# Layer 2's second pass with its weights in PSUM, three banks of sums and shorter unread products; setup's scales moved forward

**Trace summary.** The page is one execution under the profiler, slowest core; times in us unless marked ns, Lnnn a source line. Parts: engine busy times, 40 slices in busy tenths (PEclk is TensorE's granted clock), DMA queues, the critical chain, the costliest instruction groups (busy, mean ns, idle before and its releaser), DMA issues.

```text
span 2398.3 us, 46928 instructions
## 1 busy us (share of the span) xinstructions
PE 2085.7 (87%) x11098; PEld 1631.5 (68%) x11098; DVE 1442.4 (60%) x5846; ACT 1308.3 (55%) x5137; POOL 1186.7 (49%) x1244
## 2 busy tenths in 40 slices
PE   4788788887487778888799999999899999999998
PEld 3456555565244444454378888888799999999997
DVE  7788777778377767666256576657533444333443
ACT  4677777776345545544256575657654444434443
POOL 4777777750577777774577777776120000000000
PEclk9997777779678878778899798969999999999999
DMA  3232333345545555553444444444720100000002
GB/s 107 66 87 75 104 104 105 104 125 170 151 125 142 138 135 139 139 138 100 111 108 106 117 116 107 117 114 111 303 96 16 31 28 28 20 16 20 28 28 67
DMA packets 195201, 236.35 MB, mean 99 GB/s; under 512 B 65616, under 2 KB 155214, under 8 KB 194798
## 3 DMA queue, kind: packets, MB, share of 16 engines
q0 software_dynamic: 50176, 131.74, 21.2%
q1 hardware_dynamic: 138964, 98.67, 13.7%
q10 hardware_dynamic: 5786, 2.88, 0.4%
HBM read 186.94 MB, written 46.19 MB: 97 GB/s over the span
## 4 chain that ended last, share of the span: by engine, by line
PE 54%; issue 3%; DVE 2%; POOL 1%; DMA 1%; ACT 0%; SPq 0%; DVEq 0%; ACTq 0%
PE banks L3214 11%; PE banks L3210 11%; PE banks L2276 7%; PE banks L2332 4%; PE banks L1916 4%; PE banks L3216 4%; PE banks L2820 2%; PE banks L2333 2%; PE banks L2335 2%; POOL arena L234 1%; PE banks L3240 1%; DMA arena<-gat_table,arena 1%; PE banks L1918 1%; PE banks L2298 0%; PE banks L2308 0%
## 5 line engine op out<-in xcount | busy, mean ns | idle before, releaser
L3210 PE MATMUL banks<-counts,u_parts 128*128 128x448 f32 x1323 | 488.8, 369 | 3.1 <-DVE u_parts L3347 3.1
L3214 PE MATMUL banks<-counts_even,u_parts 128*128 128x448 f32 x1323 | 485.7, 367 | 0.0
L234 POOL DMA_INDIRECT arena<-value_table,arena x392 | 378.1, 965 | 210.3 <-DMA ed_table<-arena 91.1
L234 POOL DMA_INDIRECT arena<-gat_table,arena x392 | 398.5, 1017 | 159.1 <-issue 89.6
L234 POOL DMA_INDIRECT arena<-h_table,arena x392 | 380.2, 970 | 140.7 <-issue 93.9
L3398 DVE CAST counts_even<-counts 128x448 fp32r<-128x448 bf16 x450 | 163.1, 391 | 317.5 <-PE banks L3214 288.6
L1916 PE MATMUL banks<-arena 128*128 128x265 f32 x784 | 310.6, 509 | 3.8 <-DVE arena L1799 2.7
L3210 PEld LDWEIGHTS banks<-counts,u_parts 128*128 128x128 f32 x1323 | 249.1, 188 | 24.5 <-ACT arena L2837 3.3
L3214 PEld LDWEIGHTS banks<-counts_even,u_parts 128*128 128x128 f32 x1323 | 249.2, 188 | 21.6 <-DVE counts_even L3398 0.3
L929 PEld LDWEIGHTS banks<-arena 128*128 128x128 f32 x784 | 173.5, 253 | 123.6 <-issue 116.2
L3320 ACT ACTIVATE counts_even<-counts 128x896 fp32r<-128x896 bf16 x123 | 117.4, 955 | 207.2 <-PE banks L3214 194.8
(11 more groups left out here) (326 smaller groups left out, 4369.6 us busy)
## 6 DMA issues: line engine op xcount, KB each, us to landing
arena<-ed_table SPq DMA_DIRECT2D x784, 0.5 KB
arena<-turned_rows SPq DMA_DIRECT2D x27, 448.0 KB, 3.2
adj_rows<-arena SPq DMA_DIRECT2D x5, 2400.0 KB, 10.1
counts<-adj_rows SPq DMA_DIRECT2D x1, 7200.0 KB
sums_rows<-arena SPq DMA_DIRECT2D x49, 132.5 KB
adj_rows<-arena SPq DMA_DIRECT2D x4, 1600.0 KB, 8.6
arena<-h_table,arena POOLq DMA_INDIRECT x392
arena<-value_table,arena POOLq DMA_INDIRECT x392
```

The costliest lines, as they stand in the source:

```text
L234: return e.indirect_dma_start(into, None, table, bass.IndirectOffsetOnAxis(ap=index.bitcast(U32), axis=0))
L3210: e.matmul(banks[:, 2 * r, 0:HALFW], weight, C_odd[:, w0:w0 + HALFW], start=start, stop=stop)
L3214: x = e.matmul(banks[:, 2 * r + 1, 0:HALFW], weight, tile(n), start=start, stop=stop)
```

**Timings so far.**

| | before |
|---|---|
| median of three runs | 2404.31 us (2397.61 to 2406.9) |
| profiled execution | 2400.02 us, span 2398.3 us |
| TensorE busy | 2085.7 us (87%) |
| VectorE busy | 1442.4 us (60%) |
| ScalarE busy | 1308.3 us (55%) |
| GpSimd busy | 1186.7 us (49%) |
| mean granted clock of TensorE | 0.885 |
| products that sum the second pass run | 1191.3 to 1702.3 us |

**Task.**

```python
edge_index = jnp.stack([src, dst])
h = jnp.maximum(_layernorm(x, axis=-1), 0.0)
x = x + _L0_gnn_ref(h, src, dst, edge_weight, ...)      # weighted sums over edges
h = jnp.maximum(_layernorm(x, axis=-1), 0.0)
x = x + _L1_gnn_ref(h, edge_index, ...)                 # means over edges, two products
h = jnp.maximum(_layernorm(x, axis=-1), 0.0)
x = x + _L2_gnn_ref(h, edge_index, edge_weight, ...)    # attention and a GCN, two layers each
h = jnp.maximum(_layernorm(x, axis=-1), 0.0)
x = x + _L3_gnn_ref(h, edge_index, ...)                 # nine steps of diffusion
```

```python
def _gat_layer(x, src, dst, W, a_src, a_dst, concat):
    for h in range(W.shape[0]):
        Wh = x @ W[h]
        e = leaky_relu((Wh @ a_src[h])[src] + (Wh @ a_dst[h])[dst], 0.2)
        att = _seg_softmax(e, dst, n)
        outs.append(segment_sum(att[:, None] * Wh[src], dst))
    ...
def _rel_gcn_layer(x, src, dst, w, W):
    norm = w / maximum(segment_sum(w, dst)[dst], 1e-16)
    return relu(segment_sum(norm[:, None] * (x @ W)[src], dst))
```

**Change tried.** The nine weights of a batch's edges are copied by ScalarE into PSUM bank 1 (`weights_copied`), and `spread` reads them there; the copy waits until the products of the batch before have been made. Bank 1 was the fourth bank of sums, so three remain, and sums are stored six chunks behind TensorE, not seven. The unread product after a chunk has 256 columns from the first block of nodes on, where it had 512; before that both are run, as before. `split` waits with VectorE's own counter in place of two semaphores. In setup, the scales of each part of the normalization are computed right after its variances are, ahead of the conversion of the edge lists that they stood behind.

```diff
                 norm.variances(e, 0)
+                norm.scales(e, 0)
+                norm.variances(e, 1)
                 e.wait_ge(edges_s, 48)
                 e.tensor_copy(sf, raw["s"]).then_inc(rel_made, 1)
-                norm.scales(e, 0)
-                norm.variances(e, 1)
+                norm.scales(e, 1)
+                norm.variances(e, 2)
                 e.wait_ge(edges_d, 48)
                 do(e.tensor_copy(df, raw["d"]))
-                norm.scales(e, 1)
-                norm.variances(e, 2)
+                norm.scales(e, 2)
...
                 for j, (v, o, t, n) in enumerate(turns):
-                    if j == T:
-                        norm.scales(e, 2)
...
-            NBK = 4
-            bank_of = lambda c: (4, 5, 6, 1)[c // PER % NBK]
+            NBK, LAG_OUT = 3, 6
+            weights_near = banks[:, 1, 0:BC * (H + 1)].rearrange("p (c h) -> p c h", h=H + 1)
+            bank_of = lambda c: (4, 5, 6)[c // PER % NBK]
...
                 def spread(c):
-                    e.wait_ge(e2_a, nb0 + b + 1)
-                    e.wait_ge(e2_less, nb0 + b + 1)
+                    e.wait_ge(e2_near, b + 1)
...
                     e.tensor_tensor(S[c % RS], OH[b % RO][:, j, :].unsqueeze(1).broadcast_to([P, H + 1, WIN + 1]),
-                                    A[k3][:, j, :].unsqueeze(2).broadcast_to([P, H + 1, WIN + 1]), ALU.mult).then_inc(e2_spread, 1)
+                                    weights_near[:, j, :].unsqueeze(2).broadcast_to([P, H + 1, WIN + 1]), ALU.mult).then_inc(e2_spread, 1)
...
                             sums(c)
-                            busy(512, *(() if p >= min(nodes.begins) else (256,)))
+                            busy(*((256,) if p >= min(nodes.begins) else (512, 256)))
...
+                def weights_copied(b):
+                    if b:
+                        e.wait_ge(e2_spread, nc0 + BC * b)
+                    e.wait_ge(e2_a, nb0 + b + 1)
+                    e.wait_ge(e2_less, nb0 + b + 1)
+                    e.activation(weights_near, A[b % R3], ACT.Copy).then_inc(e2_near, 1)
...
                     for q in range(SLOTS):
+                        if q == 1 and 3 <= p < NBATCH + 3:
+                            weights_copied(p - 3)
...
-                            if c >= 7:
-                                store(c - 7)
+                            if c >= LAG_OUT:
+                                store(c - LAG_OUT)
```

More of the change, by code:

```diff
@@ L1552, in build @@
         e2_windows = sem("e2_windows")
+        e2_near = sem("e2_near")
         of_windows = [sem(f"e2_windows{k}") for k in range(3)]
         e2_next, e2_masks = sem("e2_next"), sem("e2_masks")
-        e2_hi, e2_rest, e2_mid, e2_split = (sem(f"e2_{k}") for k in ("hi", "rest", "mid", "split"))
+        e2_hi, e2_split = sem("e2_hi"), sem("e2_split")
         SLOTS, AFTER, LEAD, PER = 10, 11, 2, 3
@@ L2224, in split @@
                         e.wait_ge(e2_split, b)
[L2225 to L2228, removed]
+                    rest = dve_own.do(e.tensor_tensor(RST, A[k3], hi, ALU.subtract))
+                    e.wait_ge(dve_own.sem, rest)
+                    middle = dve_own.do(e.tensor_copy(mid, RST))
+                    e.wait_ge(dve_own.sem, middle)
                     e.tensor_tensor(lo, RST, mid, ALU.subtract).then_inc(e2_split, 1)
@@ L2462, in act @@
                 whole = PER * (NGR - 1)
-                for c in range(NC - 7, whole):
+                for c in range(NC - LAG_OUT, whole):
                     store(c)
```

**Outcome.** Run time went up by 2.4%.

The changed kernel took 2480.11 us in the median of four runs (2445.64 to 2497.1), against 2402.15 us for the kernel before (four runs, 2397.61 to 2406.9). The ratio is 1.0244, with a 95% interval of 1.0181 to 1.0306, so it is slower; whether by more than 2% the interval leaves open. Runs more than 1.5% above the fastest of the same kernel are left out of every ratio here, of the changed kernel's four those at 2490 and 2497 us. The profile is of its fastest run, with a span of 2443.8 us where the kernel before had 2398.3.

A forecast was written before the change was run, and what follows sets the result against it. The prediction took GpSimd's gathers to bound layer 2's second pass, and layer 0 too. Its terms, 3.4 us from the tail minus 1 us plus 2.5 us from setup, gave about 5 us: 2399 us, range 2385 to 2411.

The forecast's parts named there:

- GpSimd sets the pace, so a shorter TensorE stream changes little: Layer 2's second pass: gather plus gap, 1.33 us a chunk, sets the pace; TensorE's shorter stream counts only after the last gather.
- Half of the product saves 3.4 us in the tail: After layer 2's last gather, some 30 chunks each save 0.11 us, half the 512-column product's 0.22 us: 3.4 us.
- About 1 us lost to the copy and the three banks: In the tail, one ScalarE copy per batch and stores closely following TensorE with three banks cost about 1 us.
- Setup gives 2.5 us: In setup, scales ready about 2 us sooner start the first gather about 2.5 us sooner, which arrives at the end.
- The other side: Less unread work and closer waits idle TensorE, its clock halves in more stretches and the tail: about 2420 us; slower 0.12.

**Why the prediction was wrong.**

About 5 us were to be won, with 2399 us forecast; the change lost 2.4% instead.

**The main cause: the shorter unread product let TensorE's clock fall.** In the three kernels that differ in the unread product alone, the granted clock with 512 unread columns after a chunk was 0.91 in the second pass (1190 to 1700 us), with 256 it was 0.75, and with none 0.56. The shorter product put alone into the kernel before made it slower by a ratio of 1.01 (1.0031 to 1.017), and leaving the product out by 1.0439 (1.0407 to 1.0472). In the changed kernel, which also has 256, the clock was 0.75 too. With a second product of 256 columns put beside the first in the changed kernel, everything else of the change kept, the ratio was 1.0002 (0.9973 to 1.0031), against the 1.0244 of the change. So the shorter product is what the loss hangs on, but alone it brings 1.0 of the 2.4%. The rest of the change without it brings 0.45%. The two sum to about 1.5%; whether more comes of them together, the intervals leave open.

The pass of the changed kernel runs late in two places. While gathers are issued, TensorE at the lower level is slower than a gather and its gap, so the ring of gathered rows fills and the last gather starts at 1693.79 us, not 1669.56; and the tail behind it takes 56 us, not 33, with 40 chunks still to sum where 31 were.

**GpSimd sets the pace, so a shorter TensorE stream changes little.** This is the step that failed. It fits the kernel before (a mean gap of 0.305 us in front of a gather, none of 302 over 0.35 us), but only at the clock of before. The step assumed that TensorE stays faster than the gathers when work is taken from it. With the clock at 0.50 from 1300 us on, the kernel without unread products made one chunk in 1.56 us, while a gather with its gap takes 1.33 us. Work taken away cost more than it gave.

**Half of the product saves 3.4 us in the tail.** This was a saving of 0.11 us for each chunk summed behind the last gather. It was there at the higher level: 0.69 us a chunk in place of 0.79 at the end of the pass. But most of the tail ran at a clock of 0.50 to 0.67, and it grew by 23 us. The term had the wrong sign, because it was priced at the clock that the product itself had helped to hold.

**About 1 us lost to the copy and the three banks.** That they cost something was right, and the size was off. The copy stands ahead of each batch's first product on VectorE and so delays VectorE's split of the weights into three bf16 parts, which TensorE needs: it waited 12.8 us for it where it had waited 1.5. With 512 columns put back and the copy and banks kept, the clock was 0.92, the pass 7.9 us longer than before, and the ratio 1.0045 (1.0011 to 1.008). Beside the shorter product the pass was 12.6 us longer than with that product alone, in one profiled execution of each. What of this is the copy's and what the banks' was not settled: with the copy left out and the three banks kept, TensorE waited 7.1 us for ScalarE to store sums out of the banks, and the ratio was 1.0159 (1.0086 to 1.0232).

**Setup gives 2.5 us.** It gave next to nothing. The first scales came at 9.10 us in place of 10.41, but VectorE then waited 1.59 us for the second part of the input. The last step of that part's variances began at 13.45 us, where it had begun at 13.11, and the first gather started at 25.30 us in place of 25.09. Over all traces it started at 25.09 to 25.66 us in three kernels with the old setup and at 24.87 to 25.30 in four with the new one, 0.28 us sooner in the mean. The step took the order of VectorE's program for the limit where the input's arrival was close behind.

**The other side.** The way to slower was named: less unread work, TensorE idling more, a clock at half in more stretches, the tail at that level, about 2420 us, and a chance of 0.12. The clock and the tail came that way, but not by idling. In the changed kernel TensorE was recorded busy 7.9 us less of the 510 us than before; but with the shorter product alone it was busy for 501.20 us, 2.6 us more than before, and the clock was 0.75 all the same. The size missed the gathers, which TensorE held up by 24 us, and the chance was too low: the trace of before already has stretches at 0.50 with TensorE recorded busy all the time.

```profile
1340.00:1350.00 10.00, 10.00 (x49) 8.35 (x47) 4.91 (x24) 4.12 (x26) 7.56 (x9) 0.50 0.44 116
1350.00:1360.00 10.00, 10.00 (x49) 8.81 (x49) 4.08 (x19) 3.88 (x23) 7.56 (x9) 0.50 0.41 109
```

**What to carry to other kernels.**

Unread products with which TensorE's clock stays up are not idle work to be trimmed by their length: before shortening them, look at the granted clock of the stretch and price every matmul of it at the other level too. An engine that only just keeps up with another becomes the pace as soon as its clock falls, and then the whole stream grows, not the part that was cut. A copy that moves an operand to a nearer memory must also be looked at for what stands behind its wait on the engine that reads it.

**What was not expected of the hardware.**

TensorE's clock fell without TensorE idling by the records: without unread products it was recorded busy for 508.79 us of 510 and its clock was 0.56, while with 512 columns, the copy and its waits it was busy for 488.80 us and its clock was 0.92. What in TensorE's work the clock follows, these runs do not show. The Trainium skill, "TensorE: Matmul & The Clock Gate", section "The HAM clock gate (the "warmup" mystery)", says that the throttled state, at 1.2 GHz and not 2.4, is the default and that activity releases it. The two levels agree with this trace, which has stretches at 0.50 and at 1.00. The Trainium skill, on the same page, section "HAM oscillation — how this bites in real kernels", puts the falls in a kernel that it profiles down to gaps in which the engine waits for data. Here the kernel with the fewest gaps had the lowest clock, so gaps do not explain its falls, and the measurement decides.

GpSimd's gathers were shorter where VectorE's product read one operand from PSUM. Their mean between 1250 and 1650 us was 966 to 980 ns in three kernels that read the weights from PSUM, and 1016 to 1025 ns in four that read them from SBUF, while the product itself took 300 ns against 307. The changed kernel (980 ns) and the same with the copy left out and the weights read from SBUF (1022 ns) differ in nothing else. The Trainium skill, "SBUF — State Buffer", section "Who interferes with whom", states that a VectorE instruction with two inputs in SBUF contends with a GpSimd instruction that reads SBUF, and that one with at most one, outside the modes that use two ports, does not. The shorter gathers agree with that. Some 45 ns of 392 gathers are about 18 us of GpSimd's time, but no gain is seen at the end of the pass. In the changed kernel gathers waited for TensorE, and with 512 columns put back the last gather started at 1659.54 us, 10.0 us sooner than before, while the sums still ended at 1709.5 us and not at 1702.3.
